# An attention layer with conditioning: the values of the head in front come ahead of an odd tile's transposes

## The chip, the cores and the metric

One NeuronCore of a Trainium2 chip runs the whole program. The metric is the device time of one execution in microseconds (us), the median of several. The engines are TensorE (PE in the profile; its weight loads are listed as PEld), VectorE (DVE), ScalarE (ACT), GpSimd (POOL) and SyncE (SP), which here only issues DMAs.

## What is computed

A transformer layer over x of 2 x 1024 x 256 with 16 heads of width 16, an additive bias of 1024 x 1024 floats per head, and a boolean mask:

```python
x = _ln(src) * (1.0 + scale) + shift
scores = jnp.einsum('bhqd,bhkd->bhqk', q / math.sqrt(HEAD_DIM), k)
scores = scores + attention_bias
scores = jnp.where(src_mask, -jnp.inf, scores)
probs = jax.nn.softmax(scores, axis=-1)
ctx = jnp.einsum('bhqk,bhkd->bhqd', probs, v)
x = x + (ctx @ Wo + bo)
h = _ln(x) * g2 + beta2
return x + _gelu2(h @ W1 + b1) @ W2 + b2
```

The change lies in the attention part, which runs once for each of the 2 x 16 = 32 heads (u = 0 to 31 in the code).

## The kernel before

**Stages.** A first stage (to about 70 us) normalises x and makes q, k and v. The attention stage runs 32 heads, one after the other, and overlaps them. A last stage (from about 580 us) projects and runs the feed-forward part. Heads 0 and 1 stand alone in the code, heads 2 to 29 run in loops of two heads, heads 30 and 31 stand alone again.

**One head.** Its 1024 queries are cut into T = 8 tiles t of 128 queries. For each tile:
- POOL adds the mask to the bias tile in `ring[:, t]` (L755; not for tile 6, whose mask TensorE adds with two extra matmuls, L288). The order is tile 0 to 5, then 7.
- TensorE computes the scores (`scores`, L291, two bf16 matmuls of 512 columns) into one of two pairs of PSUM banks.
- DVE (`shift`, L304) adds scores and bias and takes the row's extreme: 1.22 us.
- ACT (`exponentials`, L311) takes the exponential in place in the ring.
- TensorE transposes the tile (`transposes`, L857) in two halves of four 128 x 128 pieces, each half into one of three PSUM banks in turn (banks 4, 5, 7: half h of tile t takes number (2t + h) mod 3).
- The halves are copied into `big` (`pts`): the first half by ACT (L836), the second by DVE (L798); of tiles 2 and 5 both by ACT. When the second half is transposed, SP issues the load of the next head's bias tile t into the ring.

**Values.** One head later, the transposed probabilities are multiplied with v: `values(u - 1, ..., kt)`, L870, four small products a tile kt of keys, recorded as eight matmuls and eight loads, all accumulated in PSUM bank 6. Behind tile 7 ACT saves bank 6 to `raw_ctx` (`save_raw`, L688), TensorE transposes it back into the same bank 6 (`back`, L695), and DVE takes the reciprocal of the sums (L702) and writes the normalised context (`normalise`, L709). So bank 6 has to be read by `normalise` before the values of the next head may start. `values` says so at kt == 0: it waits for all saves of its head, for `raw_saved`, and for `ctx_stored`, which `normalise` raises.

**What sets the order.** Each engine runs its list in the order written. TensorE's list is `head`: at step t it issues the scores two tiles ahead (tile t + 2, which for t = 6 and 7 are tiles 0 and 1 of the next head), the transposes of tile t, at t = 0 `back` of head u - 2, and at odd t the values of key tiles t - 1 and t of head u - 1. DVE's list at step t is: shift of tile t + 2, at t = 0 the reciprocal, the copy of tile t, at t = 0 `normalise`. ACT's is: exponential of tile t + 1, at t = 0 `save_raw`, the copy or copies of tile t, at t = 4 a small copy of v (L830).

**Waits that matter here.** The scores of tile t + 2 wait for the shift of tile t. The transposes of tile t wait for its exponential and, each half, for the save that frees its bank: the first half of tile 0 for DVE's copy of tile 7 of the head in front, the second half of tile t + 1 for ACT's copy of the first half of tile t.

Of the kernel before, what the change touches and what calls it, by code (L numbers as in the profile page):

```python
# [77 lines left out]
def layer_kernel(nc, a, out):  # L78
# [8 lines left out]
    with ctx:  # L87
# [129 lines left out]
        def stored_parts(groups):  # L217

            return 16 * groups
# [59 lines left out]
        def scores(pe, u, parity, t, b):  # L279

            s = 2 * (t % 2)
            if t == 0:
                pe.wait_ge(stacks_in[parity], STACK_LOADS * (u // 2) + STACK_LOADS)

            pe.wait_ge(shifted, T * u + t + 1)
            if t in PE_MASKED:
                for c in range(S // 512):
                    nc.tensor.matmul(banks[:, s + c, :], ident_bf[:, :],  # L288
                                     neg_mask[:, b, t, c * 512:(c + 1) * 512], start=True, stop=False)
            for c in range(S // 512):  # L290
                last = nc.tensor.matmul(banks[:, s + c, :], q_st[:, parity, t * P:(t + 1) * P],  # L291
                                        k_st[:, parity, c * 512:(c + 1) * 512],
                                        start=t not in PE_MASKED, stop=True)
            last.then_inc(scores_ready, 1)
# [372 lines left out]
        def pt_bank(half, t):  # L667

            return PT_BANKS[(2 * t + half) % 3]
# [6 lines left out]
        def wait_bank_free(pe, u, t, half):  # L676

            if 2 * t + half >= 3:
                wait_half_saved(pe, u, *divmod(2 * t + half - 3, 2))
            else:  # L680
                last = max(g for g in range(2 * T) if g % 3 == 2 * t + half)
                wait_half_saved(pe, u - 1, *divmod(last, 2))
# [7 lines left out]
        def back(pe, u):  # L690

            pe.wait_ge(raw_saved, u + 2)
            pe.wait_ge(ctx_stored, u + 1)
            for i in range(QW // P):
                last = nc.tensor.transpose(banks[:, 6, i * P:(i + 1) * P],  # L695
                                           raw_ctx[:, i * P:(i + 1) * P], ident[:, :])
            last.then_inc(back_ready, 1)
# [17 lines left out]
        def transpose_ctx(pe, k):  # L715

            b, g = divmod(k, NG)
            for c in range(DC):
                for i in range(GT):
                    last = nc.tensor.transpose(banks[:, DC * g + c, i * P:(i + 1) * P],  # L720
                                               ctx_all[:, b, g * GT + i, c * P:(c + 1) * P], ident[:, :])
            last.then_inc(ctxT_ready, 1)

        def head_pairs(engine, first, end, emit):

            assert first % 2 == 0 and end % 2 == 0
            with engine.Fori(0, (end - first) // 2) as i:
                for parity in range(2):
                    emit(2 * i + first + parity, parity)
# [119 lines left out]
        @block.tensor  # L849
        def _(pe):  # L850
            def transposes(u, t):
                pe.wait_ge(probs_ready, T * u + t + 1)
                for half in range(2):
                    wait_bank_free(pe, u, t, half)
                    for k in range(HALF):
                        kt = half * HALF + k
                        last = nc.tensor.transpose(banks[:, pt_bank(half, t), k * P:(k + 1) * P],  # L857
                                                   ring[:, t, kt * P:(kt + 1) * P], ident[:, :])
                    last.then_inc(pt_ready[half], 1)

            def values(u, parity, kt):

                if kt == 0:
                    pe.wait_ge(act_saved, len(ACT_SAVES) * (u + 2))
                    pe.wait_ge(dve_saved, len(DVE_SAVES) * (u + 2))
                    pe.wait_ge(v_staged, u + 1)
                    pe.wait_ge(raw_saved, u + 1)
                    pe.wait_ge(ctx_stored, u + 1)
                for j in range(QUADS):
                    last = nc.tensor.matmul(banks[VW * j:VW * (j + 1), 6, 0:QW], v_st[:, parity, kt, :],  # L870
                                            pts[parity][:, kt, j * QW:(j + 1) * QW],
                                            start=(kt == 0), stop=(kt == T - 1))
                if kt == T - 1:
                    last.then_inc(pv_done, 1)

            def head(u, parity, b, ahead=True, before=2):

                for t in range(T):
                    if t + LEAD < T:
                        scores(pe, u, parity, t + LEAD, b)  # L880
                    elif ahead:
                        scores(pe, u + 1, 1 - parity, t + LEAD - T, b)
                    transposes(u, t)
                    if t == 0 and before >= 2:
                        back(pe, u - 2)
                    if before >= 1 and t % 2:
                        values(u - 1, 1 - parity, t - 1)
                        values(u - 1, 1 - parity, t)

            pe.sem_inc(pt_ready[1], T)  # L890
            pe.sem_inc(pv_done, 2)
            pe.sem_inc(back_ready, 1)
            pe.wait_ge(residue_ready, len(QK_BANKS) + QK * NG * B)
            scores(pe, 0, 0, 1, 0)
            pe.wait_ge(v_saved, 2 + 2 * NG * B)
            pe.wait_ge(fixed_ready, 1)
            pe.wait_ge(mask_done, T)
            head(0, 0, 0, before=0)

            for n in range(QK):  # L900
                pe.wait_ge(parts_saved[0][n], stored_parts(NG * B // 2))
            head(1, 1, 0, before=1)
            head_pairs(pe, 2, H, lambda u, parity: head(u, parity, 0))
            pe.wait_ge(mask_done, T * B)
            head_pairs(pe, H, U - 2, lambda u, parity: head(u, parity, 1))
            head(U - 2, 0, 1)
            head(U - 1, 1, 1, ahead=False)
            back(pe, U - 2)

            pe.wait_ge(shifted, LEAD + T * U)  # L910
            pe.wait_ge(ctx_stored, 1 + H)
            for k in range(NG):
                transpose_ctx(pe, k)
            for kt in range(T):
                values(U - 1, 1, kt)
# [437 lines left out]
```

## Time and profile before

| | |
|---|---|
| median of 3 runs | 699.28 us (698.94 to 699.75) |
| the profiled execution | 700.26 us |
| its span in the trace | 698.5 us |
| PE busy | 666.6 us (95%) |
| PEld busy | 474.3 us (68%) |
| DVE busy | 551.7 us (79%) |
| ACT busy | 576.9 us (83%) |
| POOL busy | 553.4 us (79%) |
| DMA | 172.58 MB, mean 247 GB/s |

Busy time of TensorE counts from the start of a matmul to its modelled end, and matmuls overlap in the pipeline, so neighbouring starts say more than the share. Some matmul records are missing from a trace. The span leaves about 1.8 us of the execution's time outside.

### The profile page before, as it was taken

Reading aid. Unit: us, or ns where it says so; the run is one execution under the profiler, and the core shown is the slowest. Engines: PE = TensorE matmul, PEld = TensorE weight load, DVE = VectorE, ACT = ScalarE, POOL = GpSimd, SP = SyncE. Lnnn points to the kernel's source line nnn. Section 1 sums busy time; section 2 is a strip of 40 time slices with the busy share of each in tenths; the row PEclk is TensorE's granted clock in tenths of the full one; section 3 lists DMA queues with packets and bytes.
Section 4 is the critical chain, followed back from the end, with each engine's and each line's share of the span. In section 5 each row is a group of like instructions: output and inputs, shape, how many; then the busy total and the mean of one; then the engine's idle time right before and its main releaser. Section 6 shows DMA issues by size and latency. Waiting matters only on the chain. (4 is left out here: it accounts for less than half of the span.)

```text
span 698.5 us, 17448 instructions
## 1 busy us (share of the span) xinstructions
PE 666.6 (95%) x5606; PEld 474.3 (68%) x5670; DVE 551.7 (79%) x1011; ACT 576.9 (83%) x826; POOL 553.4 (79%) x284
## 2 busy tenths in 40 slices
PE   6979899999999999999999999999999999999998
PEld 2546566666666666666666666666666667789897
DVE  7986978888888888888888888888888886675331
ACT  3659989899889999899989999989998996976550
POOL 0517989998999999989998999979989955282590
PEclk9989999999999999999999999999999999999999
DMA  8997898899988899989888889898998970000001
GB/s 247 301 365 255 279 329 307 275 321 296 310 280 295 293 295 292 317 286 317 299 292 301 292 296 298 292 301 308 305 300 294 294 224 3 1 1 31 31 16 46
DMA packets 68940, 172.58 MB, mean 247 GB/s; under 512 B 9328, under 2 KB 26992, under 8 KB 68912
## 3 DMA queue, kind: packets, MB, share of 16 engines
q1 hardware_dynamic: 67040, 165.65, 71.6%
q10 hardware_dynamic: 1152, 4.19, 1.7%
q0 software_dynamic: 720, 2.37, 1.1%
q8 instruction: 17, 0.28, 0.2%
q14 instruction: 11, 0.09, 0.0%
HBM read 161.69 MB, written 10.49 MB: 247 GB/s over the span
## 5 line engine op out<-in xcount | busy, mean ns | idle before, releaser
L755 POOL TENSOR_TENSOR ring<-ring,neg_mask 128x1024 f32<-128x1024 f32 x224 | 473.4, 2152 | 33.7 <-DMA ring<-in_bias 33.1
L304 DVE CUSTOM_DVE_ANT_0 ring<-banks,ring 128x1024 f32<-128x1024 f32 x256 | 312.4, 1221 | 67.9 <-issue 54.6
L311 ACT ACTIVATE ring<-ring,neg_max 128x1024 f32<-128x1024 f32 x256 | 295.0, 1152 | 38.4 <-DVE neg_max L304 31.3
L857 PEld LDWEIGHTS banks<-ident,ring 128*128 128x128 f32 x2048 | 236.1, 141 | 66.8 <-DVE big L798 16.6
L857 PE MATMUL banks<-ident,ring 128*128 128x128 f32 x2048 | 268.3, 274 | 4.7 <-DVE big L798 1.8
L836 ACT ACTIVATE big<-banks 128x512 f32<-128x512 f32 x320 | 182.1, 590 | 9.4 <-PE banks L857 9.4
L291 PE MATMUL banks<-k_st,q_st 128*128 128x512 bf16 x479 | 146.0, 381 | 5.7 <-DVE neg_max L304 2.9
L870 PE MATMUL banks<-big,v_st 128*32 128x256 f32 x2048 | 136.4, 385 | 0.2 <-DVE ctx_all L709 0.2
L798 DVE COPY big<-banks 128x512 f32<-128x512 f32 x192 | 131.4, 684 | 2.4 <-PE banks L857 2.0
L870 PEld LDWEIGHTS banks<-big,v_st 128*32 128x32 f32 x2048 | 55.0, 109 | 43.0 <-issue 20.9
L291 PEld LDWEIGHTS banks<-k_st,q_st 128*128 128x128 bf16 x512 | 42.5, 98 | 48.6 <-DVE neg_max L304 36.2
L1006 POOL TENSOR_TENSOR gated_lo<-unsplit,gated_hi 128x512 fp32r<-128x512 f32 x32 | 41.2, 1297 | 40.1 <-ACT gated_hi L1076 39.1
L1184 DVE SCALAR_TENSOR_TENSOR unsplit<-banks,cols,sig 128x512 f32<-128x512 f32 x32 | 23.7, 750 | 18.6 <-ACT sig L1069 18.4
L641 PE MATMUL banks<-big 128*128 128x512 f32 x64 | 30.4, 625 | 3.8 <-DVE big L578 3.8
L1069 ACT ACTIVATE sig<-banks,cols 128x512 f32<-128x512 f32 x32 | 22.1, 693 | 13.1 <-PE banks L1268 13.0
L768 POOL TENSOR_TENSOR ctx_all<-ctx_all,b_o_row 128x1024 f32<-128x1024 f32 x4 | 9.6, 2409 | 22.7 <-PE banks L625 22.6
L1195 DVE TENSOR_TENSOR v_all<-banks,v_all 128x512 f32<-128x512 f32 x8 | 5.5, 690 | 27.8 <-PE banks L1282 23.1
L641 PEld LDWEIGHTS banks<-big 128*128 128x128 f32 x64 | 12.5, 199 | 18.2 <-issue 12.6
L1076 ACT ACTIVATE gated_hi<-unsplit 128x512 fp32r<-128x512 f32 x32 | 20.2, 630 | 2.9 <-DVE unsplit L1184 2.9
L304 DVE DVE_READ_ACCUMULATOR2_ANT neg_max<- 128x1 f32 x256 | 21.3, 83 | 0.0
L1268 PE MATMUL banks<-hT_hi,w_hi 128*128 128x512 f32 x64 | 20.0, 394 | 0.1
L1268 PE MATMUL banks<-hT_lo,w_hi 128*128 128x512 f32 x64 | 19.8, 390 | 0.0
(126 smaller groups left out, 541.8 us busy)
## 6 DMA issues: line engine op xcount, KB each, us to landing
ring<-in_bias SPq DMA_DIRECT2D x248, 512.0 KB, 4.7
q_st<-q_parts SPq DMA_DIRECT2D x64, 96.0 KB, 4.0
ring<-in_bias ACTq DMA_DIRECT2D x8, 512.0 KB, 7.0
k_st<-k_parts SPq DMA_DIRECT2D x64, 64.0 KB, 3.7
k_st<-k_parts SPq DMA_DIRECT2D x32, 96.0 KB, 3.6
ctx_all<-in_x SPq DMA_DIRECT2D x2, 1024.0 KB, 7.0
big<-in_mask SPq DMA_DIRECT2D x2, 1024.0 KB, 11.6
w<-in_W POOLq DMA_DIRECT2D x2, 1024.0 KB, 7.6
```

Of the source, the lines that this page charges most:

```text
L291: last = nc.tensor.matmul(banks[:, s + c, :], q_st[:, parity, t * P:(t + 1) * P], k_st[:, parity, c * 512:(c + 1) * 512], start=t not in P ...
L304: nc.vector.tensor_tensor_reduce(out=ring[:, t, :], in0=banks[:, s:s + 2, :].rearrange("p b n -> p (b n)"), in1=ring[:, t, :], scale=-1.0, ...
L311: act.activation(ring[:, t, :], ring[:, t, :], ACT.Exp, scale=-1.0, bias=neg_max[:, parity, t:t + 1]).then_inc(probs_ready, 1)
L641: last = nc.tensor.matmul(banks[:, QK_BANKS[(QK * k + n) % len(QK_BANKS)], :], w[:, kc, c * P:(c + 1) * P], xT[k % 2][:, kc, :], start=(kc ...
L755: pool.tensor_tensor(ring[:, t, :], ring[:, t, :], neg_mask[:, bass.ds(u // H, 1), t, :].rearrange("p o k -> p (o k)"), ALU.add).then_inc( ...
L798: nc.vector.tensor_copy(pts[parity][:, HALF:T, t * P:(t + 1) * P], banks[:, pt_bank(1, t), :].rearrange("p (k q) -> p k q", k=HALF))\
L836: act.activation(pts[parity][:, half * HALF:(half + 1) * HALF, t * P:(t + 1) * P], banks[:, pt_bank(half, t), :].rearrange("p (k q) -> p k ...
L857: last = nc.tensor.transpose(banks[:, pt_bank(half, t), k * P:(k + 1) * P], ring[:, t, kt * P:(kt + 1) * P], ident[:, :])
L870: last = nc.tensor.matmul(banks[VW * j:VW * (j + 1), 6, 0:QW], v_st[:, parity, kt, :], pts[parity][:, kt, j * QW:(j + 1) * QW], start=(kt ...
L1006: pool.tensor_tensor(gated_lo[g][:, f, :], unsplit[:, f % STAGED, :], gated_hi[g][:, f, :].bitcast(F32), ALU.subtract)\
L1184: nc.vector.scalar_tensor_tensor(unsplit[:, f % STAGED, :], banks[:, f % UP_BANKS, :], b_1[:, f:f + 1], sig[:, f % 2, :], ALU.add, ALU.mul ...
L1268: last = nc.tensor.matmul(banks[:, f % UP_BANKS, :], (w_1_hi, w_1_lo)[left][:, kc, f * P:(f + 1) * P], (hT_hi, hT_lo)[right][b][:, DC * g ...
```

## The change

In `head` on TensorE the two calls of `values` at odd t move from behind `transposes(u, t)` (and behind `back`, which runs only at t == 0 and so never in the same step) to in front of it. Nothing else is changed; no wait is added or removed in the text, but the wait inside `values(..., 0)` now stands ahead of the transposes of tile 1.

```diff
                     elif ahead:
                         scores(pe, u + 1, 1 - parity, t + LEAD - T, b)
+                    if before >= 1 and t % 2:
+                        values(u - 1, 1 - parity, t - 1)
+                        values(u - 1, 1 - parity, t)
                     transposes(u, t)
                     if t == 0 and before >= 2:
                         back(pe, u - 2)
-                    if before >= 1 and t % 2:
-                        values(u - 1, 1 - parity, t - 1)
-                        values(u - 1, 1 - parity, t)
```

## Rows read from the trace of the kernel before

**Rows 1.** The page, busy time of each engine over the whole span.

```profile
PE 666.6 (95%) x5606; PEld 474.3 (68%) x5670; DVE 551.7 (79%) x1011; ACT 576.9 (83%) x826; POOL 553.4 (79%) x284
```

**Rows 2.** Busy time by stretch: engines' us, granted clock, DMA share, GB/s; one head.

```profile
308.60:324.40 15.80, 15.43 (x150) 10.69 (x148) 13.66 (x25) 14.29 (x21) 14.08 (x8) 1.00 0.94 305
102.00:104.00 2.00, 0.73 (x7) 0.73 (x8) 1.75 (x4) 1.53 (x4) 2.00 (x2) 1.00 1.07 253
```

**Rows 3.** Timeline of TensorE: start, length, line, count; two heads' steps.

```profile
306.71 1.04 PE L857 MATMUL banks<-ident,ring 128*128 128x128 f32 x8
...
308.91 0.38 PE L291 MATMUL banks<-k_st,q_st 128*128 128x512 bf16 x1 [0.16 <-issue]
309.34 1.09 PE L857 MATMUL banks<-ident,ring 128*128 128x128 f32 x8
310.27 0.38 PE L695 MATMUL banks<-ident,raw_ctx 128*128 128x128 f32 x2
310.49 0.59 PE L291 MATMUL banks<-k_st,q_st 128*128 128x512 bf16 x2
310.92 1.04 PE L857 MATMUL banks<-ident,ring 128*128 128x128 f32 x8
311.92 1.07 PE L870 MATMUL banks<-big,v_st 128*32 128x256 f32 x16
312.92 0.61 PE L291 MATMUL banks<-k_st,q_st 128*128 128x512 bf16 x2
...
316.87 0.38 PE L288 MATMUL banks<-neg_mask,ident_bf 128*128 128x512 bf16 x1 [0.16 <-issue]
...
332.70 0.38 PE L288 MATMUL banks<-neg_mask,ident_bf 128*128 128x512 bf16 x1 [0.16 <-issue]
```

**Rows 4.** Timeline of TensorE's weight loads, around the start of the same head.

```profile
308.68 0.11 PEld L291 LDWEIGHTS banks<-k_st,q_st 128*128 128x128 bf16 x2 [0.41 <-DVE neg_max L304]
309.34 0.86 PEld L857 LDWEIGHTS banks<-ident,ring 128*128 128x128 f32 x8 [0.54 <-DVE big L798]
```

**Rows 5.** Timeline of DVE over the same head's start.

```profile
308.60 0.68 DVE L798 COPY big<-banks 128x512 f32<-128x512 f32 x1
...
310.69 0.21 DVE L702 RECIPROCAL inv_sum<-banks 128x8 f32<-128x8 f32 x1
310.88 0.69 DVE L798 COPY big<-banks 128x512 f32<-128x512 f32 x1
311.49 0.28 DVE L709 TENSOR_TENSOR ctx_all<-banks,inv_sum 128x128 f32 x1
```

**Rows 6.** Timeline of the last head's end, no scores ahead of it.

```profile
573.10 1.07 PE L870 MATMUL banks<-big,v_st 128*32 128x256 f32 x16
...
574.11 1.09 PE L857 MATMUL banks<-ident,ring 128*128 128x128 f32 x8
...
577.82 0.38 ACT L688 ACTIVATE raw_ctx<-banks 128x256 f32<-128x256 f32 x1 [0.92 <-PE banks L870]
...
578.25 0.44 PE L695 MATMUL banks<-ident,raw_ctx 128*128 128x128 f32 x2 [0.50 <-ACT raw_ctx L688]
```

**Rows 7.** Timeline of ACT around the same head's start.

```profile
309.77 0.36 ACT L688 ACTIVATE raw_ctx<-banks 128x256 f32<-128x256 f32 x1
```

**Rows 8.** Timeline of TensorE at the start of head 2.

```profile
103.27 1.09 PE L857 MATMUL banks<-ident,ring 128*128 128x128 f32 x8 [1.39 <-DVE big L798]
...
105.86 1.07 PE L870 MATMUL banks<-big,v_st 128*32 128x256 f32 x16
106.87 0.60 PE L291 MATMUL banks<-k_st,q_st 128*128 128x512 bf16 x2
```

**Rows 9.** Timeline of POOL from 298 us on: mask additions.

```profile
298.32 14.77 POOL L755 TENSOR_TENSOR ring<-ring,neg_mask 128x1024 f32<-128x1024 f32 x7 [0.91 <-DMA ring<-in_bias]
314.82 19.12 POOL L755 TENSOR_TENSOR ring<-ring,neg_mask 128x1024 f32<-128x1024 f32 x9 [1.72 <-DMA ring<-in_bias]
```

**Rows 10.** Waits from 119 to 562 us: who waited, for whom, us, times, longest.

```profile
PE banks L870 <- DVE ctx_all L709: 0.2, 1, 0.2
```

## The prediction

> **What bounds the kernel now.** I read the page's busy times first [rows 1]: TensorE is far ahead with 666.6 of 698.5 us, but its busy time is modelled. So I read one head in the middle [rows 2] (TensorE busy 15.43 of 15.80 us, ACT 14.29, POOL 14.08, DVE 13.66, clock 1.00) and then TensorE's own order of starts [rows 3]. The reader is to look at the distance from one group's start to the next, because that is what a group costs in the stream. The period of a head is 332.70 - 316.87 = 15.83 us; both rows are the mask matmul of step 4. The groups cost:
> - scores of a tile: 310.49 to 310.92, 0.43 us;
> - transposes of a tile: `back`'s two pieces take 310.27 to 310.49, 0.11 each, so eight take 0.87; with values behind them 310.92 to 311.92 = 1.00, so that switch costs 0.13;
> - values of two tiles: 311.92 to 312.92, 1.00 us.
>
> Four odd steps of 0.43 + 1.00 + 1.00, four even ones of 0.43 + 0.87, 0.43 for the mask and 0.22 for `back` give 9.72 + 5.20 + 0.65 = 15.57. What is left of 15.83, 0.26 us, is a stall at the start of the head. The first scores matmul of that step has no record; its weight load starts at 308.68 [rows 4] and its recorded partner at 308.91, one slot of 0.22 later, so I put it at S = 308.69. Two matmuls end their slots at S + 0.43, yet the transposes of tile 0 start at 309.34 = S + 0.65, and their weight load's idle time is put down to DVE's copy L798 [rows 4]: the copy of tile 7's second half runs 308.60 to 309.28 [rows 5] and frees the bank. So TensorE's order sets the period, with one wait of 0.22 us a head on DVE.
>
> **What the change does, part by part.** No instruction is added or removed. What moves is 16 matmuls and 16 loads of values, four times a head. SP, POOL, ACT and DVE keep their lists, but all that hangs on an odd tile's transposes comes some 1.0 us later against the scores: the copies of both halves, and SP's load of the next head's bias tile.
>
> *The switches between kinds.* An odd step had transposes to values and values to scores; it will have scores to values and values to transposes. The second stands once in the trace, in the last head, which has no scores there: values start at 573.10, transposes at 574.11 [rows 6], 1.01 against the 1.00 in front of scores. That group of transposes is 1.09 long, the others 1.04 [rows 3]: its loads do not run ahead of the array, which costs 0.05 once. The switch from scores to values stands nowhere. Bounds: nothing if the 32-column loads run under the 512-column scores matmuls (a gain of 0.13 a step), twice the 0.13 of transposes to values if it is worse. I take the 0.10 to 0.13 that both known switches of values cost, as the nearest rows, so no difference. Sum: +0.05 an odd step, with bounds of -0.08 and +0.18.
>
> TensorE: Matmul & The Clock Gate in the Trainium skill says (LDWEIGHTS, the step that gets the stationary operand into the array) that loads are pulled ahead of matmuls in flight if the row groups do not conflict or if they go into the background buffer. The rows agree for transposes behind scores and disagree for loads on either side of values, where 0.10 to 0.13 us stay open; with loads hidden at every switch the result is the rival priced below.
>
> *The first wait: copy of tile 7 to transposes of tile 0.* Before, 1.00 us of values stood between the transposes of tile 7 and S, and covered most of the copy. Now the transposes of tile 7 start 0.87 + 0.05 = 0.92 ahead of S, and their last matmul ends 1.09 after their start, at S + 0.17. DVE starts 0.04 after a matmul's end (`back` ends at 310.65, the reciprocal starts at 310.69 [rows 3, 5]): S + 0.21. Copy 0.68, and 0.06 from its end to the transposes (309.28 to 309.34): S + 0.95. Before it was S + 0.65. DVE itself is free at S - 0.09, when that copy started before, so it is not late. Price: +0.30 a head; the cover that hid the rest was the values.
>
> *The second wait, the larger one: `normalise` to the values of key tile 0.* `values` at kt 0 waits for `ctx_stored`, as bank 6 is read by `normalise`. Today this wait is nearly free: it is listed with 0.2 us in all [rows 10]. The chain is transposes of tile 0 at 309.34, `back` 310.27 to 310.65, reciprocal 310.69, DVE's copy of tile 0 310.88 (it stands in front of `normalise` in DVE's list), `normalise` 311.49 to 311.77, values 311.92 [rows 3, 5]: 2.58 us from the transposes to the values. Before, the scores of tile 3 and the transposes of tile 1 filled this time. Now only the scores do. They start at S + 0.95 + 0.92 + 0.22 = S + 2.09, end their slots at S + 2.52, and the values could start at S + 2.63; the chain lets them start at S + 0.95 + 2.58 = S + 3.53. TensorE stands still for 0.9 us, and queued behind the wait are the values of tiles 0 and 1 and, new, the transposes of tile 1, with DVE's and ACT's copies of it behind them. Then 1.00 of values and 0.92 of transposes: the scores of tile 4 start at S + 5.45. Before it was 312.92 = S + 4.23. Price of both waits and one switch: +1.22.
>
> *The other odd steps* (3, 5, 7) pay only the switch: 3 x 0.05 = 0.15. The save waits leave room: ACT's copy of an odd tile's first half (0.6 us) is wanted 1.3 us after that half is transposed (0.43 of transposes left, 0.43 of scores, 0.43 of the next first half). ACT's raw save 309.77 to 310.13 [rows 7] ends S + 1.44; even 0.25 later, behind a later copy of tile 7, `back` wants it at S + 1.87.
>
> *Loads.* POOL masks seven tiles in 14.77 us and then waits 1.7 us for a DMA [rows 9], before tile 7, the one whose load follows the transposes of tile 7. That load comes 1 us later, so does POOL's chain; but with a longer head POOL has 2.4 us a head to spare instead of 1.1. I put this at nothing.
>
> *Sum.* +1.22 + 0.15 = +1.37 a head, period 17.20 us. Heads 3 to 31, 29 of them: +39.7. In head 2 TensorE already waited 1.39 us for a DVE that was late by POOL, so the first wait is not new: values start at 105.86 as the chain 103.27 + 2.58 says [rows 8], and only the 0.92 of transposes behind them and the switches are added: +1.1. Heads 0 and 1: nothing (0 has no values; 1 has no such wait, and is held by POOL). At the end there is a gain: before, the values of head 30 stood last, and the raw save (577.82) and `back` (578.25) had to wait for them [rows 6]; now the transposes of tile 7 stand there, and the save runs beneath them: -0.6, bounded by the 1.0 of the values. Together +40.2 on the profiled execution's 700.26 us (span 698.5 and 1.8 outside): 740.5. That execution was 1.0 above the median of 699.28, so the median after is 739.5.
>
> **Rivals.**
> - *Loads hidden.* If loads run ahead at scores to values and at values to transposes, steps 3, 5, 7 gain 0.10 + 0.15 each instead of losing 0.05, and step 1 loses 0.15 less behind its wait: 1.37 - 3 x 0.30 - 0.15 = 0.32 a head, 30 x 0.32 = 10: 709. Against: 574.11 [rows 6] shows the second switch not hidden. 5%.
> - *Only the first wait.* If the wait on `normalise` did not bind: 0.30 + 4 x 0.05 = 0.50 a head, 714. It would need the chain of 2.58 us to be shorter by 0.9, and no piece of it depends on TensorE's order. 4%.
> - *More waits.* If ACT's copies of odd tiles fall behind an exponential they come up to 1.15 us late. In step 5 ACT copies both halves, then must do another exponential; a stall of 0.65 us of TensorE a head would add 30 x 0.65 = 19: 759. For it: ACT is the second busiest. Against: it has 1.4 us more a head. 6%.
> - *Not slower: TensorE isn't the bound.* If the starts of TensorE were paced by the waits on saves and exponentials, each group of it would have air, and the waits at step 0 and 1 would be absorbed; from the point where the air of a head exceeds 1.37 us nothing is lost, and the tail's gain gives 698.7. Against: the blocks above fill 15.57 of 15.83 us, which leaves 0.26. 3%.
>
> **How the numbers follow.** Forecast 739.5, 82%. Its own bounds: the unknown switch, -0.13 to +0.13 in three steps (in step 1 the wait hides it) x 30 heads, -12 to +12. That is 727.5 to 751.5. The cases outside it hold 18%, so it stays: 727 to 752. A measurement can tell 0.2%, 1.4 us, from no change. Faster 0.01, same 0.02, slower 0.97.
>
> **What the profile after would show.** Period of the mask matmul 17.2 us. Transposes of tile 0 behind DVE's copy, 0.95 behind S. A new row among the waits: TensorE's values for DVE's `ctx_all` (L709), near 0.8 to 0.9 us, 30 times. Distance values to transposes 1.01, transposes behind them 1.09 long. TensorE's share falls to about 90%, the other engines' busy time stays, and the clock stays 1.00, as it did over 102 to 104 us, where TensorE was busy 0.73 of 2.00 us [rows 2]. I am wrong if scores to values is hidden (lower), if ACT's copies hold the second halves (higher), or if a slower clock shows.

## The result, and the profile after

| | before | after |
|---|---|---|
| median | 699.51 us of 4 runs (698.94 to 701.21) | 737.66 us of 4 runs (736.46 to 738.49) |
| profiled execution | 700.26 us, span 698.5 | 738.49 us, span 736.7 |

The ratio is 1.054 (95% interval 1.052 to 1.056): slower by 38.2 us. The forecast was 739.5, with a range of 727 to 752.

The page of the kernel after, busy time by engine, answers to [rows 1]:

```profile
PE 682.5 (93%) x5670; PEld 472.1 (64%) x5670; DVE 555.1 (75%) x1011; ACT 576.5 (78%) x826; POOL 553.6 (75%) x284
```

DVE, ACT and POOL do what they did before, within 3.4 us, in a span 38.2 us longer. TensorE's busy time even rises, by 16 us, though it does the same work (part of it is that 64 more of its matmuls have records here, and part that a group of transposes behind values is recorded 1.09 us long instead of 1.04). So the share of busy time says little. The starts of one head say more. Timeline of TensorE, kernel after, in the columns start, length, line and, in brackets, idle time in front of it with its releaser:

```profile
325.44 0.59 PE L291 MATMUL banks<-k_st,q_st 128*128 128x512 bf16 x2
326.39 1.09 PE L857 MATMUL banks<-ident,ring 128*128 128x128 f32 x8 [0.35 <-DVE big L798]
327.32 0.38 PE L695 MATMUL banks<-ident,raw_ctx 128*128 128x128 f32 x2
...
328.96 1.07 PE L870 MATMUL banks<-big,v_st 128*32 128x256 f32 x16 [0.83 <-DVE ctx_all L709]
...
330.89 0.59 PE L291 MATMUL banks<-k_st,q_st 128*128 128x512 bf16 x2
331.33 1.04 PE L857 MATMUL banks<-ident,ring 128*128 128x128 f32 x8
332.20 0.59 PE L291 MATMUL banks<-k_st,q_st 128*128 128x512 bf16 x2
332.73 1.07 PE L870 MATMUL banks<-big,v_st 128*32 128x256 f32 x16
333.73 1.09 PE L857 MATMUL banks<-ident,ring 128*128 128x128 f32 x8
...
342.61 0.59 PE L291 MATMUL banks<-k_st,q_st 128*128 128x512 bf16 x2
...
346.04 1.07 PE L870 MATMUL banks<-big,v_st 128*32 128x256 f32 x16 [0.74 <-DVE ctx_all L709]
...
359.68 0.59 PE L291 MATMUL banks<-k_st,q_st 128*128 128x512 bf16 x2
```

Here S, the first scores matmul of step 0, is 325.44. Transposes of tile 0 start at S + 0.95, for DVE's copy of tile 7; the values of key tile 0 at S + 3.52, for `normalise`; the scores of tile 4 at S + 5.45. The forecast had 0.95, 3.53 and 5.45; before, the transposes were at S + 0.65 and the scores of tile 4 at S + 4.23 [rows 3]. From S to S two heads on is 359.68 - 325.44 = 34.24, so a head takes 17.12 us in place of 15.83.

DVE's side of the first of these heads and of the next, timeline of the kernel after:

```profile
325.64 0.69 DVE L798 COPY big<-banks 128x512 f32<-128x512 f32 x1 [0.26 <-PE banks L857]
...
327.74 0.21 DVE L702 RECIPROCAL inv_sum<-banks 128x8 f32<-128x8 f32 x1 [0.26 <-PE banks L695]
...
328.54 0.28 DVE L709 TENSOR_TENSOR ctx_all<-banks,inv_sum 128x128 f32 x1
...
344.90 0.21 DVE L702 RECIPROCAL inv_sum<-banks 128x8 f32<-128x8 f32 x1
...
345.61 0.28 DVE L709 TENSOR_TENSOR ctx_all<-banks,inv_sum 128x128 f32 x1
```

The first row is the copy of tile 7's second half. Before the change it started as soon as DVE was free [rows 5]; now it starts at S + 0.20 and has waited 0.26 us for the transposes. In the second head `normalise` follows the start of the reciprocal by 0.71 us, in the first by 0.80, and the values there come at S + 3.43 instead of 3.52.

The waits of the kernel after, 119 to 590 us, in the columns who, for whom, us in total, times, longest:

```profile
PE banks L870 <- DVE ctx_all L709: 22.3, 28, 1.1
```

The wait for `ctx_all`, 0.2 us in all before [rows 10], is 22.3 us over 28 heads, 0.80 each. POOL's wait for DMA is 65.0 us in all here; no wait of TensorE hangs on it in the heads shown, so it is spare time in a longer head. One head by stretch, in the columns of [rows 2]:

```profile
327.50:344.70 17.20, 16.01 (x150) 10.58 (x149) 13.71 (x23) 14.33 (x21) 15.26 (x9) 1.00 0.79 276
```

DVE and ACT do the same 13.7 and 14.3 us as before, and the granted clock is 1.00, the level of 2.4 GHz, in spite of TensorE's standing still twice a head.

### The profile page after: what moved, and what is told of

Same layout as the page of the kernel before. It is cut to its first block, busy times and chain, and to the rows that moved or that the text cites. A ratio compares the mean times of both kernels' runs of the same rounds, so it can differ in the third digit from the quotient of the medians.

```text
span 736.7 us, 17540 instructions
## 1 busy us (share of the span) xinstructions
PE 682.5 (93%) x5670; PEld 472.1 (64%) x5670; DVE 555.1 (75%) x1011; ACT 576.5 (78%) x826; POOL 553.6 (75%) x284
## 4 chain that ended last, share of the span: by engine, by line
PE 79%; DVE 9%; issue 4%; ACT 4%; POOL 1%; DMA 1%; DVEq 1%; SPq 0%; ACTq 0%; POOLq 0%
PE banks L857 32%; PE banks L870 17%; PE banks L291 11%; PE banks L1282 6%; PE banks L1268 5%; DVE big L798 3%; PE banks L288 2%; POOL ring L755 1%; PE banks L641 1%; PE banks L1245 1%; DVE ctx_all L709 1%; PE banks L695 1%; DMA ring<-in_bias 1%; ACT neg_mask L417 1%; DVE big L555 1%
## 5 line engine op out<-in xcount | busy, mean ns | idle before, releaser
L857 PEld LDWEIGHTS banks<-ident,ring 128*128 128x128 f32 x2048 | 226.4, 140 | 101.6 <-DVE big L798 36.5
L857 PE MATMUL banks<-ident,ring 128*128 128x128 f32 x2048 | 274.8, 277 | 13.4 <-DVE big L798 12.5
L836 ACT ACTIVATE big<-banks 128x512 f32<-128x512 f32 x320 | 184.0, 596 | 74.5 <-PE banks L857 67.6
L291 PE MATMUL banks<-k_st,q_st 128*128 128x512 bf16 x512 | 152.3, 379 | 0.7 <-DVE v_all L265 0.6
L291 PEld LDWEIGHTS banks<-k_st,q_st 128*128 128x128 bf16 x512 | 49.9, 98 | 12.2 <-DVE v_all L265 1.1
L1268 PE MATMUL banks<-hT_hi,w_lo 128*128 128x512 f32 x64 | 19.7, 389 | 0.0
```

The lines of the kernel that those rows point to most:

```text
L836: act.activation(pts[parity][:, half * HALF:(half + 1) * HALF, t * P:(t + 1) * P], banks[:, pt_bank(half, t), :].rearrange("p (k q) -> p k ...
L1268: last = nc.tensor.matmul(banks[:, f % UP_BANKS, :], (w_1_hi, w_1_lo)[left][:, kc, f * P:(f + 1) * P], (hT_hi, hT_lo)[right][b][:, DC * g ...
```

## Experiments

The theory is two waits of TensorE and a small price of switching between kinds of matmul. Its main rival, once the result was known, is that each of the four moved steps costs the same, since the order of matmuls costs by itself. The first five experiments split the move by step; the next three take pieces of the chain to `normalise` forward, one of them in the kernel before; the last spreads the values otherwise. For each the time is a median with its ratio to the kernel before on the same chip, and the period of a head is read from the start of `back` (L695), two heads apart, on TensorE's timeline.

### The move at t = 1 alone

```diff
+                    if before >= 1 and t in (1,):
+                        values(u - 1, 1 - parity, t - 1)
+                        values(u - 1, 1 - parity, t)
                     transposes(u, t)
                     if t == 0 and before >= 2:
                         back(pe, u - 2)
-                    if before >= 1 and t % 2:
+                    if before >= 1 and t % 2 and t not in (1,):
                         values(u - 1, 1 - parity, t - 1)
                         values(u - 1, 1 - parity, t)
```

> The kernel before with the move at t = 1 alone. Theory (two waits of TensorE: on DVE's copy of tile 7, and on normalise): only the second wait and one switch. Transposes of tile 0 stay at S + 0.65, the chain of 2.58 us lets the values start at S + 3.23, then 1.00 + 0.92: scores of tile 4 at S + 5.15 in place of S + 4.23, +0.92 a head, 30 heads: +27.6 us, some 727. Rival (each moved step costs the same, because the switches between kinds of matmul cost more than read): a quarter of the 38.2 measured, +9.5, 709.

726.38 us, ratio 1.040 (1.037 to 1.042): +27.3 us, against the theory's 27.6 and the rival's 9.5. Timeline of TensorE:

```profile
303.16 0.42 PE L695 MATMUL banks<-ident,raw_ctx 128*128 128x128 f32 x2
...
318.26 0.61 PE L291 MATMUL banks<-k_st,q_st 128*128 128x512 bf16 x2
318.92 1.09 PE L857 MATMUL banks<-ident,ring 128*128 128x128 f32 x8
...
321.50 1.07 PE L870 MATMUL banks<-big,v_st 128*32 128x256 f32 x16 [0.84 <-DVE ctx_all L709]
...
336.59 0.43 PE L695 MATMUL banks<-ident,raw_ctx 128*128 128x128 f32 x2
```

The transposes of tile 0 come 0.66 behind the scores (318.26 to 318.92), as before the change; the values come 2.58 behind them (321.50), for `normalise`. Period 33.43 / 2 = 16.71 us, +0.88. One moved step carries over two thirds of the loss, so the steps are not equal.

### The move at t = 7 alone

The same edit with `(7,)` in both places.

> The kernel before with the move at t = 7 alone. Theory: only the first wait. Transposes of tile 0 at S + 0.95 in place of 0.65, and 0.05 for the cold start of the transposes of tile 7: +0.35 a head, 30 heads +10.5, less 0.6 at the end of the last head: +9.9, 709.4. No wait for ctx_all beyond a few hundredths, as the transposes of tile 1 stay in front. Rival (equal steps): +9.5 as well, so this run separates the theories only together with the others; a rival that ACT's late copy of tile 7 holds back the raw save would show back later than S + 1.88.

709.14 us, ratio 1.013 (1.011 to 1.016): +10.1, against 9.9. Timeline of TensorE:

```profile
311.99 0.59 PE L291 MATMUL banks<-k_st,q_st 128*128 128x512 bf16 x2
312.93 1.09 PE L857 MATMUL banks<-ident,ring 128*128 128x128 f32 x8 [0.35 <-DVE big L798]
313.86 0.38 PE L695 MATMUL banks<-ident,raw_ctx 128*128 128x128 f32 x2
...
346.17 0.38 PE L695 MATMUL banks<-ident,raw_ctx 128*128 128x128 f32 x2
```

The transposes of tile 0 are 0.94 behind the scores and wait for DVE's copy; `back` follows 0.93 later with no wait for the raw save, which rules that rival out. Period (346.17 - 313.86) / 2 = 16.15 us, +0.32.

### The move at t = 3 and t = 5 alone

The same edit with `(3, 5)`.

> The kernel before with the move at t = 3 and t = 5 alone, where no wait is touched. Theory: two switches of 0.05, +0.10 a head, +3 us, 702.5, and the wait at tile 0 unchanged at S + 0.65. Rival (equal steps): +19, 718. Rival (ACT's copies late): a new wait on ACT's copies in front of the transposes of tile 6, over 0.3 us a head, +9 or more.

705.70 us, ratio 1.009 (1.007 to 1.011): +6.6, against 3, 9 or more, and 19. It is none of the three. Period (344.63 - 312.64) / 2 = 16.00 us, +0.17. Timeline of TensorE:

```profile
311.32 0.61 PE L291 MATMUL banks<-k_st,q_st 128*128 128x512 bf16 x2
311.77 1.04 PE L857 MATMUL banks<-ident,ring 128*128 128x128 f32 x8
312.64 0.38 PE L695 MATMUL banks<-ident,raw_ctx 128*128 128x128 f32 x2
...
324.59 0.59 PE L291 MATMUL banks<-k_st,q_st 128*128 128x512 bf16 x2
325.30 1.09 PE L857 MATMUL banks<-ident,ring 128*128 128x128 f32 x8
...
344.63 0.38 PE L695 MATMUL banks<-ident,raw_ctx 128*128 128x128 f32 x2
```

The transposes of tile 7 come 0.71 behind their scores where 0.43 is the cost of the scores: a wait of 0.28 us that I had not foreseen. It is on the exponential of tile 7, which ACT runs from 324.02 to 325.17 in this run. In return the wait at tile 0 is gone: scores at 311.32, transposes at 311.77.

2 x 0.05 + 0.28 - 0.21 = 0.17, the period's change. Thirty heads make 5.1 of the 6.6 us. Of the rest, 0.6 stands in the last head, whose `back` comes 15.20 us behind the one in front, 14.63 before the change; the other 0.9 is left open. Which of the two steps brings the exponential's wait is settled by the next run.

### The move at t = 5 alone

The same edit with `(5,)`.

> The kernel before with the move at t = 5 alone, to say which of the two steps of the run with t = 3 and 5 brought the wait of tile 7's transposes. Theory: tile 5 is the one whose two halves ACT both copies; transposed 1 us later they push the exponential of tile 7 back, so the transposes of tile 7 wait some 0.28 us for it, and in turn the wait at tile 0 (0.21 us) goes, as DVE's copy of tile 7 is then early enough: +0.05 + 0.28 - 0.21 = +0.12 a head, period 15.95, +3.6 us, 702.7. Rival (it comes from tile 3 or from both): period 15.88, +1.4 us.

702.85 us, ratio 1.0044 (1.0027 to 1.0061): +3.3 on this chip's 699.59, against 3.6 and 1.4. Timelines of TensorE and of ACT:

```profile
310.47 0.38 PE L695 MATMUL banks<-ident,raw_ctx 128*128 128x128 f32 x2
...
342.37 0.38 PE L695 MATMUL banks<-ident,raw_ctx 128*128 128x128 f32 x2
```

```profile
320.83 1.08 ACT L836 ACTIVATE big<-banks 128x512 f32<-128x512 f32 x2 [0.38 <-PE banks L857]
321.80 1.15 ACT L311 ACTIVATE ring<-ring,neg_max 128x1024 f32<-128x1024 f32 x1
```

Period 31.90 / 2 = 15.95, +0.12 as forecast. ACT waits 0.38 us for tile 5's transposes, copies both halves, and only then starts the exponential of tile 7, at 321.80 to 322.95; TensorE's transposes of tile 7 follow at 323.08. Tile 5 with its two copies on ACT brings this wait by itself.

### The move at t = 3, 5 and 7, not at t = 1

The same edit with `(3, 5, 7)`.

> The move at t = 3, 5 and 7, the values of key tiles 0 and 1 left behind the transposes of tile 1. Theory: the first wait and three switches, no wait on normalise. The move at 3 and 5 alone showed a wait of the transposes of tile 7 on their exponential (0.28 us), which here the values in front of them cover. +0.30 + 4 x 0.05 - 0.05 = 0.45 a head, 30 heads +13.5, less 0.6: +13, some 712. Rival (the moves add up as in the runs of t = 7 and of t = 3, 5): 10.1 + 6.6 = +16.7, 716.

711.46 us, ratio 1.018 (1.016 to 1.020): +12.4, against 13 and 16.7. Timeline of TensorE:

```profile
298.71 0.38 PE L695 MATMUL banks<-ident,raw_ctx 128*128 128x128 f32 x2
...
331.20 0.38 PE L695 MATMUL banks<-ident,raw_ctx 128*128 128x128 f32 x2
```

Period 32.49 / 2 = 16.25, 0.10 above the run with t = 7 alone: so two more moved steps cost 0.05 each, the price of the switches, and nothing else. The values in front of tile 7's transposes cover the exponential's wait: ACT ends that exponential at 311.18, and the transposes, behind the values, start only at 312.13. The steps add up: 0.88 (t = 1) + 0.32 (t = 7) + 0.10 (t = 3 and 5 beside t = 7) = 1.30 a head, against 17.12 - 15.83 = 1.29 for the change.

### The change, with normalise ahead of DVE's copy of tile 0

```diff
                     if t == 0 and normalises:
                         invert_sums(dve, u - 2)
+                        normalise(dve, u - 2)
                     if t not in ACT_TILES:
                         dve.wait_ge(pt_ready[1], T + T * u + t + 1)
...
-                    if t == 0 and normalises:
-                        normalise(dve, u - 2)
```

> The changed kernel with one edit on DVE: at t = 0 normalise comes in front of the copy of tile 0, not behind it. Theory: normalise starts about 0.25 us behind the start of the reciprocal instead of 0.80 (parity means 0.71 to 0.80), the values of key tiles 0 and 1 about 0.5 us earlier, and the wait on ctx_all falls from 0.83 to about 0.3: -0.5 x 30 = -15 us, some 723. The copy of tile 0 comes 0.3 us later, which nothing waits for. Rival (the wait is not what sets the head): within 1 us of 737.7.

735.67 us, ratio 1.053 (1.051 to 1.055): 2.0 us below the change, against 15. The two ratios' intervals overlap, so the times alone don't tell the two kernels apart; the periods below do. The forecast missed, and the reason stands in DVE's timeline and in the records of line L709 with its register instructions (DVEq, the engine's sequencer; min, median and max ns). Lines behind 709 are numbered a little differently in this kernel.

```profile
326.38 0.21 DVE L702 RECIPROCAL inv_sum<-banks 128x8 f32<-128x8 f32 x1 [0.27 <-PE banks L695]
327.12 0.29 DVE L709 TENSOR_TENSOR ctx_all<-banks,inv_sum 128x128 f32 x1 [0.52 <-DVE inv_sum L702]
```

```profile
L709 DVEq FUSED_REGOPS  x3: 262/263/263, 309.6 to 343.7; - x3
```

`normalise` starts 0.74 us behind the reciprocal, not 0.25. It writes to an address that depends on the head in the loop, and its register work (0.26 us, and 0.04 in a second record) stands behind the wait for the reciprocal: it begins at 326.63, 0.25 behind the reciprocal's start, and its second record ends at 327.07. In the kernel after it begins as far behind the reciprocal, at 327.98, and runs under the copy of tile 0. So the copy was hardly a term of the chain, and the experiment took away 0.06 us (17.12 to 17.06), not 0.5. In heads 30 and 31, which are outside the loop, the address is fixed: there `normalise` followed 0.24 us behind in the last head before the change (578.73 and 578.97), from which I had drawn the 0.25. The two records are 0.30 of the 0.50 between 0.24 and 0.74; the rest lies between the records.

### The change, with the whole chain to normalise taken forward

```diff
 # TensorE
+                    if t == 0 and before >= 2:
+                        back(pe, u - 2)
                     transposes(u, t)
-                    if t == 0 and before >= 2:
-                        back(pe, u - 2)
 # ScalarE: this block now ahead of exponentials(...)
                     if t == 0:
                         act.wait_ge(pv_done, u + 1)
                         if saves:
                             save_raw(act, u - 2)
 # VectorE
                         dve.wait_ge(pv_done, u + 1)
+                        if normalises:
+                            invert_sums(dve, u - 2)
+                            normalise(dve, u - 2)
```

(The two calls leave their old places at t == 0.)

> The changed kernel with the chain to normalise taken forward: at t = 0 ACT saves raw_ctx ahead of its exponential, TensorE transposes it back ahead of tile 0's transposes (in the time in which these wait for the copy of tile 7), and DVE does the reciprocal and normalise ahead of the shift of tile 2. Theory: back starts near S + 0.76, normalise ends near S + 2.2, the values of key tile 0 start where their turn is, near S + 2.4, with no wait. Scores of tile 4 at S + 4.36, period near 16.1 us, some 708. Rival (what costs is the order of matmuls, not the wait on normalise): within 2 us of 737.7.

707.57 us, ratio 1.013 (1.011 to 1.015): 30 us of the 38 are back, against 708 and the rival's 737.7. Timelines of TensorE and DVE (transposes are L856 and values L869 here):

```profile
310.88 0.59 PE L291 MATMUL banks<-k_st,q_st 128*128 128x512 bf16 x2
311.57 0.44 PE L695 MATMUL banks<-ident,raw_ctx 128*128 128x128 f32 x2
...
312.76 0.59 PE L291 MATMUL banks<-k_st,q_st 128*128 128x512 bf16 x2
313.28 1.07 PE L869 MATMUL banks<-big,v_st 128*32 128x256 f32 x16
...
343.80 0.44 PE L695 MATMUL banks<-ident,raw_ctx 128*128 128x128 f32 x2
```

```profile
312.75 0.29 DVE L709 TENSOR_TENSOR ctx_all<-banks,inv_sum 128x128 f32 x1 [0.43 <-DVE inv_sum L702]
```

With S = 310.88, `back` is at S + 0.69, `normalise` ends at S + 2.16, and the values start at S + 2.40, 0.52 behind their scores (312.76), against 0.53 in the steps with no wait of the kernel after. Period 32.23 / 2 = 16.11. The values still stand in front of the transposes in all four steps, and the wait on `normalise` is gone. The edit saves one thing more: the two pieces of `back` (0.22 us) now run while TensorE would wait for DVE's copy of tile 7 anyway, and the scores of tile 3 come at S + 1.88 instead of S + 2.10 (the transposes of tile 0 start at 311.84, S + 0.96, behind it). So of the 1.01 us a head that come back, 0.22 is this and about 0.80 the wait on `normalise`, which is its mean length in the kernel after. The wait, not the order of matmuls, was the large part.

### The kernel before, with back earlier

The edits on TensorE and ScalarE of the last experiment on the kernel before; DVE and the values as they were.

> The kernel before, values untouched, with back at t = 0 ahead of tile 0's transposes and ACT's save of raw_ctx ahead of its exponential. Theory: TensorE there waits 0.21 us for DVE's copy of tile 7; back's 0.22 us fit into it (raw_ctx saved near S + 0.5, back at S + 0.63, transposes at S + 0.85 with their loads hidden, next scores at S + 1.72 in place of 1.80): -0.08 a head, 696.7 to 697.5. Rival (the exponential of tile 1, 0.4 us later, holds TensorE or ACT): no gain or slower, 699 to 705.

698.75 us against 699.59, ratio 0.9989 (0.9976 to 1.0002): no difference that this measurement can tell, so the forecast gain of 2 to 3 us missed. Timeline of TensorE:

```profile
307.73 0.61 PE L291 MATMUL banks<-k_st,q_st 128*128 128x512 bf16 x2
308.35 0.44 PE L695 MATMUL banks<-ident,raw_ctx 128*128 128x128 f32 x2
...
324.27 0.43 PE L695 MATMUL banks<-ident,raw_ctx 128*128 128x128 f32 x2 [0.18 <-ACT raw_ctx L688]
```

In one head of a pair `back` starts at S + 0.62 and the next scores (309.50) at S + 1.77, 0.03 earlier than before. In the other, with S = 323.49, the raw save is late, `back` starts at S + 0.78 and the next scores (325.41) at S + 1.92, and the gain is lost. The next `back` is at 340.02, so the period is (340.02 - 308.35) / 2 = 15.84, unchanged. The rival's reason, a late exponential, isn't what holds it: TensorE's wait is on the raw save.

### The values of four tiles at t = 3 and t = 7

```diff
-                    if before >= 1 and t % 2:
-                        values(u - 1, 1 - parity, t - 1)
-                        values(u - 1, 1 - parity, t)
+                    if before >= 1:
+                        for kt in {3: (0, 1, 2, 3), 7: (4, 5, 6, 7)}.get(t, ()):
+                            values(u - 1, 1 - parity, kt)
```

> The kernel before with the values of four key tiles at t = 3 and four at t = 7, each behind the transposes, in place of two at every odd t. Theory: a block of values costs 0.86 us a pair of tiles and 0.27 for its two switches (0.13 in, 0.10 out, 0.05 for the start), so two blocks fewer save some 0.5 us a head, and 2 us of values in front of S cover the copy of tile 7 whole: 0.2 us more. If DVE and ACT keep up: period 15.1 to 15.3, 677 to 683. Rival: the scores come in a burst with 2 us between, shift and exponential (14.3 us of ACT a head) fall behind and TensorE waits for exponentials: at or above 699.

729.06 us, ratio 1.043 (1.041 to 1.045): the forecast of 677 to 683 missed, and the rival came true. Timelines of TensorE and DVE:

```profile
325.50 0.59 PE L291 MATMUL banks<-k_st,q_st 128*128 128x512 bf16 x2
326.61 1.09 PE L857 MATMUL banks<-ident,ring 128*128 128x128 f32 x8 [0.51 <-ACT ring L311]
```

```profile
330.66 1.23 DVE L304 CUSTOM_DVE_ANT_0 ring<-banks,ring 128x1024 f32<-128x1024 f32 x1 [1.88 <-issue]
```

A block of values is 1.93 us long (327.62 to 329.55) and holds back the scores behind it. So twice a head DVE stands idle for 1.7 to 1.9 us before it has scores to shift, and TensorE in turn waits for the exponential of the tile in front of each block: 1.11 us from scores to transposes where 0.43 is the cost. Spread over the odd steps, as in the kernel before, the values leave no such gap.

## Why the prediction was right, point by point

**The bound and the first wait.** Right. TensorE's order sets the period; the transposes of tile 0 came at S + 0.95 as forecast, and the move at t = 7 alone costs 0.32 a head, for 0.30 + 0.05.

**The second wait.** Right, and the largest term: the move at t = 1 alone costs 0.88 a head against 0.92 by the same reckoning, and taking the chain forward gives 30 us back, 0.80 of each 1.01 us by this wait. The chain of 2.58 us was too long by 0.10 in every second head (S + 3.43, not 3.53), where `normalise` follows the reciprocal sooner. That makes the mean 0.05 a head too high. Another 0.03 lies in the three other odd steps: from the scores of tile 4 to the next S it is 342.61 - 330.89 = 11.72, where the forecast had 17.20 - 5.45 = 11.75. Together that is the period: 17.12 measured, 17.20 forecast, 0.08 x 29 = 2.3 us of the total, about the 1.8 by which the median missed. One link was read wrongly though the chain's length was right: the copy of tile 0 stands in front of `normalise`, but with the copy out of the way `normalise` still came 0.74 us behind the reciprocal, behind its own register work.

**The switches.** The cost of 0.05 an odd step holds: 0.10 for two. The unknown one, scores to values, runs from 332.20 to 332.73 after, 0.53 for scores of 0.43: 0.10, the value I had taken from its neighbours. Transposes to values had been read once, at 310.92 to 311.92 [rows 3]; in the other odd steps before the change it is 0.97 (as 326.79 to 327.76), a switch of 0.10 and not 0.13. On the other side of the values 332.73 to 333.73 is 1.00 and the transposes are 1.09 long. The loads are not hidden at either switch. This row is from the timeline of TensorE's weight loads, kernel after:

```profile
332.72 0.59 PEld L870 LDWEIGHTS banks<-big,v_st 128*32 128x32 f32 x16 [0.42 <-issue]
```

The first load of values starts at 332.72, 0.01 ahead of its matmul, and that of the transposes behind them at 333.72, 0.01 ahead as well; the load for the scores behind transposes starts at 332.09, 0.11 ahead. What holds the loads at a switch no run shows. TensorE: Matmul & The Clock Gate in the Trainium skill says (LDWEIGHTS) that loads are pulled ahead of matmuls in flight if the row groups do not conflict or if they go into the background buffer. These rows agree for the scores behind transposes and not for the loads on either side of values. With loads hidden at every switch the result would have been 709.

**The other odd steps.** The sum was right and the argument had a gap. In it I had walked through the saves that free banks and the raw save, not the exponentials; only the rival "More waits" names step 5, where ACT copies both halves and then has another exponential to do. The exponential of tile 7 does come late when tile 5 is transposed later, as the runs with t = 5 show, by 0.28 us where the rival had 0.65. In the full change this costs nothing, as the values at t = 7 cover it. The claim that ACT has room was thus true of the whole and false of a part of it.

**Head 2.** Missed by little: I had the first wait as not new there. TensorE's wait for DVE's copy at 103.50 is 1.67 us in place of 1.39 [rows 8], about the same 0.3 as elsewhere. But this place varies by itself: the first `back` stands at 101.70 to 104.48 us in the eleven traces, so its part of the total can't be checked that closely.

**The end.** The size came out, the reason did not, and that is luck. From the transposes of tile 6 in the last head to `back` it is 612.80 to 616.42, 3.62 us, and was 574.11 to 578.25 [rows 6], 4.14: -0.5 for the forecast 0.6. The forecast had the raw save run beneath the transposes of tile 7. These are rows of the timelines of TensorE before, then of TensorE and ACT after:

```profile
575.61 1.15 PE L857 MATMUL banks<-ident,ring 128*128 128x128 f32 x8 [0.41 <-ACT ring L311]
```

```profile
615.99 0.38 ACT L688 ACTIVATE raw_ctx<-banks 128x256 f32<-128x256 f32 x1
...
616.42 0.44 PE L695 MATMUL banks<-ident,raw_ctx 128*128 128x128 f32 x2 [0.53 <-ACT raw_ctx L688]
```

The raw save stands behind ACT's copy of tile 7 and starts at 615.99, when those transposes (614.80 to 615.89) are over; from the start of the last group to `back` it is 1.62 us, and was 1.57. What went away is TensorE's wait of 0.41 for the exponential of tile 7 (575.61): the values now stand in front of these transposes and cover it.

**TensorE's share** was forecast at about 90% and is 93%, as modelled lengths fill part of the gaps. The clock held at 1.00 as forecast.

## What to carry to other kernels

An in-order engine that sets the period pays for every wait at the place where it stands in its list, so before moving a block forward, look for a wait inside it that today is met just in time: here one of 0.2 us in the whole trace became 22 us. Write out the chain that the wait hangs on, from its first step on the same engine, and compare it with what stands between in the new order. The work moved away from behind a step was also cover for that step's copy; count both sides.

## What the runs showed of the hardware that was not expected

- For `normalise`, whose address depends on the loop's variable, DVE's sequencer has 0.26 + 0.04 us of register work ahead of the instruction. It ran under the copy of tile 0 where that stood in between. Behind a wait on the instruction just before it is in full view: reciprocal to `normalise` 0.74 us in the loop, 0.24 with a fixed address.
- From scores (bf16, 512 columns) to values (32 columns of weights) TensorE leaves 0.10 us open (332.20 to 332.73, where 0.43 is the cost). From values to what follows it leaves 0.13: a block of 16 takes 1.00, and one of 32, in the run with four tiles at once, 1.87 (327.62 to 329.49), so 16 by themselves take 0.87. The first transposes behind values or behind a wait cost 0.05 more than others (334.65, the next start, is 0.92 behind 333.73, and 327.32 is 0.93 behind 326.39). From transposes to scores no such gap is seen (332.20 is 0.87 behind 331.33).
